# Reading the ranks' bank right behind the residual

## The edit

The sum of ranks and base (`rk`) and the update of `base`, the two operations that read O1, stood behind the first three `maxes`, around the first statistics. They now stand behind the residual, ahead of the first `maxes`. The rest of the slots' arithmetic stays where it was.

```diff
+                def residual_and_ranks(c, d):
+
+                    if c is not None:
+                        residual(c, 0)
+                        residual(c, 1)
+                    if d is not None:
+                        sch.begin(d.k)
+                        dve.wait_ge(s["rank_done"], d.k + 1)
+                        sch.add(dve.tensor_tensor(rk[:], O[1][:, 0:T * E].rearrange("p (t e) -> p t e", t=T),
+                                                  base[:, 0:E].unsqueeze(1).broadcast_to([P, T, E]), ALU.add))
+                        sch.sync()
+                        sch.add(dve.tensor_tensor(base[:, 0:E], base[:, 0:E], O[1][:, T * E:(T + 1) * E], ALU.add))
...
-                    if d is not None:
-                        sch.begin(d.k)
-                        dve.wait_ge(s["rank_done"], d.k + 1)
-                        sch.add(dve.tensor_tensor(rk[:], O[1][:, 0:T * E].rearrange("p (t e) -> p t e", t=T),
-                                                  base[:, 0:E].unsqueeze(1).broadcast_to([P, T, E]), ALU.add))
                     stats(0)
                     if d is not None:
-                        sch.sync()
-                        sch.add(dve.tensor_tensor(base[:, 0:E], base[:, 0:E], O[1][:, T * E:(T + 1) * E], ALU.add))
                         sch.add(dve.tensor_tensor(rsel[:], rk[:], onehot[:, 0:T, :], ALU.mult))
                     stats(1)
...
-                    if c is not None:
-                        residual(c)
+                    residual_and_ranks(c, d)
                     if a is not None:
                         maxes(a, 0)
                         maxes(a, 1)
```

More of the change, by code:

```diff
@@ L741, in context, with residual @@
                     dve.tensor_tensor(ctxn[:, c, :], cn[:, c, :], rden[:], ALU.mult).then_inc(s["ctx_done"], 1)
[L743 to L750, removed]
+                def residual(b, u):
+                    dve.wait_ge(s["wo_done"], T * b.k + 2 * u + 2)
+                    if u == 0:
+                        dve.wait_ge(s["xb_done"], b.k + 1)
+                    dve.tensor_tensor(pay[b.h][:, 2 * u:2 * u + 2, 0:H],
+                                      SC[u][:].rearrange("p (t c) -> p t c", t=2),
+                                      pay[b.h][:, 2 * u:2 * u + 2, 0:H], ALU.add).then_inc(s["x1_done"], 1)
+                def residual_and_ranks(c, d):
[9 more added lines that the diff above has]
+                        sch.add(dve.tensor_tensor(base[:, 0:E], base[:, 0:E], O[1][:, T * E:(T + 1) * E], ALU.add))
                 def mean2(c):
```

## The program it belongs to

```python
x = x + jnp.tanh(g_xattn[0]) * _L0_xattn_ref(_layernorm(x), ctx_1024, ctx_1024, mask, ...)
x = x + jnp.tanh(g_ffn[0]) * _L0_ffn_ref(_layernorm(x), ...)

# in _L0_ffn_ref:
route = jax.nn.sigmoid(x @ Wr + br)
max_prob = jnp.max(route, axis=1, keepdims=True)
max_ind = jnp.argmax(route, axis=1)
for e in range(n_experts):
    mask = (max_ind == e)[:, None].astype(x.dtype)
    y = jax.nn.gelu(x @ W1[e], approximate=False) @ W2[e]
    out = out + mask * y
out = out * max_prob
```

## The kernel as it stood

| what | before |
|---|---|
| time, median of 3 | 528.55 us (527.66 to 528.8) |
| the profiled execution: time, span | 528.33 us, 526.6 us |
| TensorE (PE) busy | 454.8 us, 86% |
| VectorE (DVE) busy | 394.8 us, 75% |
| ScalarE (ACT) busy | 306.0 us, 58% |
| GpSimd (POOL) busy | 183.2 us, 35% |
| reads of the ranks' bank (L818, L823) | 8 of each, from 92.2 to 240.0 us |
| fourth maxima with VectorE idle ahead of them | at 95.94, 121.54, 147.35, 172.38 and 198.20 us, 1.28 or 1.29 us each |

### Its profile

The page is one execution under the profiler, slowest core; times in us unless marked ns, Lnnn a source line. Parts: engine busy times, 40 slices in busy tenths (PEclk is TensorE's granted clock), DMA queues, the critical chain, the costliest instruction groups (busy, mean ns, idle before and its releaser), DMA issues.

```text
span 526.6 us, 9208 instructions
## 1 busy us (share of the span) xinstructions
PE 454.8 (86%) x3314; PEld 364.0 (69%) x3314; DVE 394.8 (75%) x704; ACT 306.0 (58%) x471; POOL 183.2 (35%) x193
## 2 busy tenths in 40 slices
PE   4798999889898988750389999999999999999993
PEld 3344555454545544430389999999999999999993
DVE  3757798888888887857377877878778787787861
ACT  3446756455545623310476776867768687686860
POOL 6592161637362535435002322124221242212311
PEclk9999999999999997975599999999999999999998
DMA  6464112221120202012985767867678666776400
GB/s 180 128 215 102 54 48 60 78 65 51 50 82 1 65 17 82 31 51 82 298 302 191 229 211 250 268 205 230 211 246 275 197 221 209 250 266 198 132 21 21
DMA packets 56333, 77.30 MB, mean 147 GB/s; under 512 B 9162, under 2 KB 47179, under 8 KB 56288
## 3 DMA queue, kind: packets, MB, share of 16 engines
q1 hardware_dynamic: 52272, 65.51, 39.3%
q0 software_dynamic: 4016, 11.20, 6.0%
HBM read 65.50 MB, written 11.77 MB: 147 GB/s over the span
## 4 chain that ended last, share of the span: by engine, by line
PE 44%; DMA 2%; DVE 2%; ACT 2%; issue 1%; SPq 1%; POOL 0%; POOLq 0%
PE O L1387 20%; PE S L1374 15%; PE T L1374 8%; DMA g<-bins 2%; DVE h_l L1312 1%; PE X L1360 1%; ACT h_h L1272 1%; ACT h_f L1268 1%; DVE w_l L1294 0%; POOL out L1237 0%; DVE xe L1307 0%; SPq L285 0%; SPq L284 0%; SPq L1211 0%; DVE o L1326 0%
## 5 line engine op out<-in xcount | busy, mean ns | idle before, releaser
L1237 POOL DMA_INDIRECT out<-o,o_idx x39 | 63.9, 1639 | 210.6 <-DVE o L1326 169.0
L1387 PE MATMUL O<-w_h,h_h 128*128 128x256 f32 x312 | 91.8, 294 | 1.9 <-DVE h_l L1312 1.5
L1387 PE MATMUL O<-w_h,h_l 128*128 128x256 f32 x312 | 88.2, 283 | 0.0
L1387 PE MATMUL O<-w_l,h_h 128*128 128x256 f32 x312 | 88.2, 283 | 0.0
L1374 PE MATMUL S<-xeT_h,w_h 128*128 128x256 f32 (+1 forms) x240 | 67.6, 281 | 2.1 <-DVE xeT_l L1317 2.1
L1374 PE MATMUL S<-xeT_l,w_h 128*128 128x256 f32 (+1 forms) x240 | 67.8, 283 | 0.0
L1374 PE MATMUL S<-xeT_h,w_l 128*128 128x256 f32 (+1 forms) x240 | 67.7, 282 | 0.0
L1312 DVE TENSOR_TENSOR h_l<-h_f,h_h 128x512 fp32r<-128x512 f32 x78 | 51.8, 687 | 20.7 <-ACT h_h L1272 20.7
L1299 DVE TENSOR_TENSOR w_l<-w_raw,w_h 128x2048 fp32r<-128x2048 f32 x23 | 52.6, 2289 | 14.5 <-ACT w_h L1259 14.5
L1387 PEld LDWEIGHTS O<-w_h,h_h 128*128 128x128 f32 x312 | 59.4, 191 | 4.5 <-DVE h_l L1312 2.9
L1387 PEld LDWEIGHTS O<-w_l,h_h 128*128 128x128 f32 x312 | 59.6, 191 | 0.0
(11 more groups left out here) (202 smaller groups left out, 1037.5 us busy)
## 6 DMA issues: line engine op xcount, KB each, us to landing
w_raw<-W SPq DMA_DIRECT2D x46, 1024.0 KB, 6.7
g<-bins SPq DMA_DIRECT2D x16, 260.0 KB, 2.8
xt<-x SPq DMA_DIRECT2D x8, 512.0 KB, 3.7
pay<-x SPq DMA_DIRECT2D x8, 512.0 KB, 3.6
bins<-padding POOLq DMA_DIRECT2D x2, 1170.0 KB, 8.1
mi<-mask SPq DMA_DIRECT2D x8, 128.0 KB, 3.9
miT<-maskT SPq DMA_DIRECT2D x8, 128.0 KB, 4.1
g<-bins SPq DMA_DIRECT2D x7, 130.0 KB, 2.1
```

Of the source, the lines that this page charges most:

```text
L1237: pool.indirect_dma_start(out=out_rows, out_offset=bass.IndirectOffsetOnAxis(ap=o_idx[b.h][:, t:t + 1], axis=0), in_=o_sb[b.h][:, t, :], i ...
L1387: mm = pe.matmul(O[t][:, 0:H], hh[b.h][:, f, z], ww[b.h][:, f, :], start=(f == 0 and n == 0), stop=(f == FC - 1 and n == 2))
```

## Measured

Run time went down by 0.69%.

The changed kernel takes 524.28 us (median of 20 runs, 521.47 to 529.05) against 528.5 us before (20 runs, 525.75 to 530.43). The ratio is 0.9931, with a 95% interval of 0.9912 to 0.9951: 2.6 to 4.7 us less. The profiled execution of it took 525.58 us, 1.3 us over its median.

What follows compares the result with a forecast made beforehand. In each full step TensorE and VectorE were taken to wait for each other in turn, within the chain. 5 x 1.3 = 6.5 us less 5 x 0.05 gave 6.2 us: 528.55 to 522.3 us, range 520.0 to 525.5.

Steps and rivals of the forecast that it cites:

- The wait that was removed: Attention stage, five-block steps: TensorE's second value products idle 1.46 us for VectorE's second O1 read, then VectorE idles 1.28 us.
- No cost at the first maxima: Between residual and first maxima: the two reads nearly fit VectorE's 0.39 us idle time; 0.05 us of delay allowed.
- The other outcome: Reads delay the first maxima 0.4 us in five steps, GpSimd's wait takes the gain: 530.5 us; slower given 0.02.
- 1.3 us a step: Full steps: value products start up to 1.46 us earlier, fourth scores ready near 120.1 instead of 121.5; 1.3 us gained.
- both go on without slack: Behind the fourth maxima: maxima turned, TensorE's key scores and VectorE's two reciprocals follow without slack; no separate size.
- GpSimd's chain: Second statistics through scatter and row reload to bias: little slack once steps are shorter, can eat some gain; no size.
- Nothing behind the five gaps: Later steps have no maxima and the ranks come last there, so they gain nothing; only five steps show the gap.

Runs made afterwards that it cites:

- second profile of the changed kernel: The changed kernel run once more with nothing altered, to see whether TensorE's clock falls at the same place: 524.62 us, ratio 0.993 to the kernel before.

## Looking back

### Why the prediction was right in its direction and too large in its size

**The wait that was removed: right, and the main cause of the outcome.** The prediction said that TensorE's second value products waited, 1.46 us a step, for VectorE's second read of the ranks' bank, and that VectorE then waited 1.28 us for the scores behind those products. With the two reads moved ahead of the first maxima, both waits are gone in all five full steps, and the kernel takes 524.28 us instead of 528.5. With VectorE's new order kept and only TensorE's start made late again, both waits came back, at 1.44 to 1.46 us for VectorE, and the kernel took 530.02 us. So the whole gain comes from TensorE's earlier start; the order on VectorE gives nothing by itself.

**No cost at the first maxima: right.** The prediction allowed 0.05 us a step for the reads at their new place. From the residual to the first maxima it is 1.65 us before and after in the step looked at. The other outcome that it named, the reads holding up the maxima by 0.4 us, didn't come about.

**1.3 us a step: the step of the prediction that failed.** It took the gap ahead of the fourth maxima as the gain of the whole step, since behind these maxima "both go on without slack". The gap did close, by 1.36 us. But the way from VectorE's mean copy, the last operation of the second statistics, to its next residual became shorter by only 0.49 us (16.94 to 16.44 us, mean of four steps). VectorE's routing lies in it and meets GpSimd's addition of the bias, which holds one small operation until it is done. In three of the four steps the addition starts as long behind the mean copy as before (11.61 and 11.67 us in one), so an earlier VectorE is held longer: 2.31, 2.05 and 2.14 us instead of 1.66, 1.48 and 1.56. In these three that is some 0.6 of the 0.9 us given back; some 0.3 more went to VectorE's wait for ScalarE's exponential (0.24 to 0.57 us in one step). In the fourth step the residual itself waited 2.57 us for the addition. The prediction named GpSimd's chain as what can eat some of the gain but put no price on it, and it left the held routing out. With the addition cut to one column of 256 the change gave 6.84 us (523.8 to 516.96), and 1.09 us in that part of the step. What the traces show for a full step is 0.49 + 0.18 = 0.67 us instead of the forecast 1.25; the 0.18 comes from the two reads that no longer stand behind the third maxima.

**Nothing behind the five gaps: right within 0.1 us.** The prediction counted five gaps and gave the later steps nothing. The period that has the fifth gap, from one mean copy to the next, took 20.47 us before (196.75 to 217.22) and 19.35 after (196.40 to 215.75), so this gap gave 1.1 us, more than the others. Its gain came through TensorE: the way to the residual was no shorter (15.60 and 15.74 us), but behind it VectorE had idled 1.29 us for the last product of the ranks. That product started at 214.64 us before and at 212.90 after, 1.74 earlier, and the wait is gone. (Both periods have some 6 us at a granted clock of 0.50; in the second profile of the changed kernel, which hasn't, the period took 17.70 us.) With TensorE's start made late again the period took 20.75 us, and VectorE idled 1.18 us for the ranks. The period behind it, with no gap, gained 0.1 us (17.75 to 17.66).

**The sum by what was measured.** Four periods at 0.67, 1.1 for the fifth gap, 0.18 for the two reads in the step ahead of the first gap and 0.1 in the period behind the last are 4.1 us, beside 4.2 measured. The forecast was 6.2, and its range held the result. That 4.1 meets 4.2 is in part luck, since the sum leaves the clock out: the profiled execution of the changed kernel lost 1.4 us to it in these steps, and it was 2.75 us faster than that of the kernel before (525.58 and 528.33).

**The clock: not foreseen, and not settled.** In both profiles of the changed kernel TensorE's granted clock fell from 1.00 to 0.50 for about 3 us in the second of the five steps, and in one of them in the third as well, at 1.1 to 1.5 us each. In the one profile of each of the four other kernels, those before and with the late start and both with the bias cut, it kept 1.00 there. Ahead of the fall in the second step TensorE had idled 0.5 us for the one-hot values, which come out of the held routing, and 0.8 us more for exponentials of ScalarE. But in the third step it idled 0.37 us for the one-hot values and 0.83 for the residual in one of these profiles, and the clock didn't fall. That the held routing brings the fall is only argued, and how many of the timed runs have it isn't known. Over whole runs the mean granted clock hardly differs: 0.947 to 0.961 in the 20 runs of the changed kernel, mean 0.954, and 0.950 to 0.960 in 19 runs of the kernel before, mean 0.955.

### What to carry to other kernels

An idle gap that closes shortens a loop only if everything on the way round can move with it: follow the loop once more from the closed gap to its start, and look for operations of a second engine whose start hangs on another chain. A small operation that lasts ten times its usual length is such a place, even where no wait is shown; here it took some 0.6 us of 1.36 in three of four steps. And where two engines share a buffer, look at who reads it last: two reads of 0.18 and 0.15 us at the wrong place in an engine's list had held the other engine for 1.46 us.

### What the runs showed of the hardware

- GpSimd's addition of 2.36 us (128x1024, f32, SBUF) held a VectorE operation of 0.18 us until it was done, which then lasted up to 2.38 us. The held one had two inputs in SBUF (1.48 and 2.05 us, and 2.38 in the second profile of the changed kernel) or was a `tensor_scalar` from SBUF to SBUF (2.31 us); a reduction (0.16 us) and a statistics operation (0.42 us) ran beside the same addition at full speed.
- TensorE's granted clock fell to 0.50 without a long stop of the engine: it had been busy for 1.59 of 2.80 us in one profile, and 0.65 of 1.50 us in the other, its single gaps there being at most 0.84 us. It doesn't fall each time: behind the last gap the kernel before went from 1.00 to 0.50 at about 202 us, and the second profile of the changed kernel kept 1.00 from 198 to 225 us.
